# A merged query and key projection, a reordered scan, and a softmax whose exponential takes minus the maximum as its bias

**Profiler page.** The page is one execution under the profiler, slowest core; times in us unless marked ns, Lnnn a source line. Parts: engine busy times, 40 slices in busy tenths (PEclk is TensorE's granted clock), DMA queues, the critical chain, the costliest instruction groups (busy, mean ns, idle before and its releaser), DMA issues.

```text
span 82.5 us, 2896 instructions
## 1 busy us (share of the span) xinstructions
PE 75.7 (92%) x1017; PEld 69.0 (84%) x1017; DVE 57.8 (70%) x272; ACT 55.9 (68%) x220; POOL 33.3 (40%) x81
## 2 busy tenths in 40 slices
PE   6999999999999999999999999999999489999900
PEld 2376789999999999899999999999899379899800
DVE  0363878888788788887888788878888969643500
ACT  4152669898989989899899898998981412222310
POOL 6800445554564465544654556446520022500000
PEclk9999999999999999999999999999999999999995
DMA  0579601115215215211511111111111200049894
GB/s 14 157 207 287 158 5 32 44 35 169 54 32 153 58 43 131 74 45 57 147 35 48 51 40 36 41 48 46 32 47 35 53 8 0 8 127 269 236 258 135
DMA packets 11583, 7.12 MB, mean 86 GB/s; under 512 B 1185, under 2 KB 10658, under 8 KB 11570
## 3 DMA queue, kind: packets, MB, share of 16 engines
q1 hardware_dynamic: 11330, 6.76, 29.3%
q0 software_dynamic: 96, 0.07, 0.5%
q10 hardware_dynamic: 144, 0.13, 0.5%
HBM read 2.76 MB, written 2.10 MB: 59 GB/s over the span
## 4 chain that ended last, share of the span: by engine, by line
PE 87%; ACT 3%; DVE 3%; issue 2%; DVEq 0%; ACTq 0%
PE bank L546 29%; PE bank L534 18%; PE bank L657 9%; PE bank L515 9%; PE bank L644 5%; PE bank L494 5%; PE bank L508 4%; PE bank L636 4%; PE bank L525 2%; DVE bank L378 1%; PE bank L521 1%; ACT hT L273 1%; DVE gz L373 1%; DVE leak_h L368 1%; ACT bank L268 1%
## 5 line engine op out<-in xcount | busy, mean ns | idle before, releaser
L242 POOL TENSOR_TENSOR x1T<-zT,hT 128x128 f32<-128x128 f32 x31 | 14.2, 457 | 26.7 <-ACT hT L273 26.7
L534 PE MATMUL bank<-hT,WhT 128*128 128x64 f32 x124 | 24.3, 278 | 0.4 <-ACT hT L273 0.2
L373 DVE SCALAR_TENSOR_TENSOR gz<-bank,zT 128x64 f32<-128x64 f32 x64 | 14.3, 224 | 10.2 <-ACT bank L268 9.1
L534 PEld LDWEIGHTS bank<-hT,WhT 128*128 128x128 f32 x124 | 18.5, 189 | 1.8 <-ACT hT L273 1.4
L268 ACT ACTIVATE bank<-bank 128x64 f32<-128x64 f32 x64 | 13.7, 215 | 4.1 <-PE bank L534 2.9
L368 DVE TENSOR_TENSOR leak_h<-hT,leak_tile 128x64 f32<-128x64 f32 x62 | 16.2, 262 | 0.0
L273 ACT ACTIVATE hT<-bank 128x64 f32<-128x64 f32 x64 | 14.3, 223 | 2.6 <-DVE bank L378 0.5
L378 DVE TENSOR_TENSOR bank<-leak_h,gz 128x64 f32<-128x64 f32 x64 | 14.9, 233 | 1.1
L279 ACT ACTIVATE q_all<-bank,cols 128x128 f32<-128x128 f32 x32 | 15.0, 480 | 0.0
L237 POOL COPY x_by_group<-x1T 128x128 f32<-128x128 f32 x32 | 13.4, 419 | 3.0 <-DVE x1T L413 1.0
L286 ACT ACTIVATE k_all<-bank,cols 128x128 f32<-128x128 f32 x29 | 14.0, 484 | 0.2
(11 more groups left out here) (78 smaller groups left out, 86.3 us busy)
## 6 DMA issues: line engine op xcount, KB each, us to landing
v_rows<-v_nat SPq DMA_DIRECT2D x32, 64.0 KB
x_nat<-in_x_dram SPq DMA_DIRECT2D x7, 256.0 KB, 3.2
out_dram<-x_nat SPq DMA_DIRECT2D x7, 256.0 KB, 3.0
x_nat<-in_x_dram SPq DMA_DIRECT2D x2, 128.0 KB, 2.8
out_dram<-x_nat SPq DMA_DIRECT2D x2, 128.0 KB, 2.9
W_sb<-in_L_cond_W_dram ACTq DMA_DIRECT2D x1, 128.0 KB, 2.9
wv_sb<-in_L_cond_Wv_dram SPq DMA_DIRECT2D x1, 128.0 KB, 3.1
wq_sb<-in_L_cond_Wq_dram SPq DMA_DIRECT2D x2, 64.0 KB, 3.1
```

The lines of the kernel that those rows point to most:

```text
L242: pool.tensor_tensor(x1T[:, t, :], zT[:, t, :], hT[:, t, :], ALU.add).then_inc(x1_ready, 1)
L373: dve.scalar_tensor_tensor(out=half(gz, c), in0=ps_th[c], scalar=1.0, in1=half(zT[:, t, :], c), op0=ALU.add, op1=ALU.mult).then_inc(gz_rea ...
L534: pe.matmul(of_step(ps_u[c], t), WhT[:, :], half(last, c), start=False, stop=True, skip_group_check=True).then_inc(u_ready[c], 1)
```

**Starting point.**

| | before |
|---|---|
| median of 3 runs | 84.21 us (83.78 to 84.64) |
| profiled execution, own time | 84.31 us |
| its span in the profile | 82.5 us |
| PE (TensorE) busy | 75.7 us, 92% |
| PEld (weight loads) busy | 69.0 us |
| DVE (VectorE) busy | 57.8 us |
| ACT (ScalarE) busy | 55.9 us |
| POOL (GpSimd) busy | 33.3 us |
| chain that ended last | PE 87%, ACT 3%, DVE 3% |

**Reference program.**

```python
# x: (128, 32, 128) = (B, T, D), float32; cond: (128, 128)
def scan(h, z, W, b, alpha):                 # first residual branch
    Wh, Wz = W[:, :D], W[:, D:]
    for t in range(T):
        gate = sigmoid(h @ Wh.T + z[:, t] @ Wz.T + b)
        h = tanh(h * (1 - alpha) + gate * z[:, t])
        hs[:, t] = h
    return hs

x = x + scan(cond, x, W, b, leak_alpha)      # x1 in the kernel

X1e = broadcast(cond over T); X = concat([X1e, x], -1)
Q1 = X1e @ Wq1 + bq1;  K1 = X1e @ Wk1 + bk1
Q2 = x @ Wq2 + bq2;    K2 = x @ Wk2 + bk2
V  = X @ Wv + bv
A  = softmax(Q2 K2^T / sqrt(D)) - alpha * softmax(Q1 K1^T / sqrt(D))
out = x + A @ V                              # per batch element, T x T attention
```

**Change tried.** One matrix of 128 x 128, Wq2 Wk2^T, is made in steps 1 to 3 of the scan (two transposes, three matmuls, two copies). The kernel multiplies x1 by it to get q, in matmuls of two steps at a time, and the scores take x1_by_group itself in the place of k; the k projection and its copies are gone. A bias column goes with q, and a 129th column of v carries the term that is the same for all keys; it is added to the maximum and taken away again. The order of TensorE, ScalarE and VectorE in the scan is new (the state of half 1 follows in its own step, not in the next), the lags are 3, and the small softmax is done in steps 8 to 15 of the scan. In the attention the exponential reads the scores in PSUM, with one instruction for each group of 32 keys and minus the scaled maximum as its bias, so that the subtraction over 128x256 is gone. TensorE does outputs 0 and 1 before the residuals 4 to 8, and ScalarE copies out six parts (before: five), the first of them ahead of its last exponential. The gate's bias is added from its three bfloat16 parts in every step.

The diff, cut to its core (what is left out: declarations of tiles, banks and semaphores, the small softmax's VectorE lines, which move into the scan unchanged):

```diff
-    LAG = 2
+    Q_LAG = 3
+    V_LAG = 3
+    A1_STEP = 8
 
     GI = P // T
...
@@ -233,6 +249,9 @@
                 pool.dma_start(col, v.rearrange("(n a) -> n a", a=1)).then_inc(ld_cols, DMA)
             pool.dma_start(bv_tile[:, :], bv.rearrange("(a n) -> a n", a=1).broadcast_to([B, D])).then_inc(ld_cols, DMA)
 
+            pool.wait_ge(ld_cols, 3 * DMA)
+            pool.tensor_copy(bk_wide[:, :], bk2_col.broadcast_to([D, B])).then_inc(bk_made, 1)
+
             def keep_x1(t):
                 pool.tensor_copy(of_batches(x1_by_group, t), by_place(x1T[:, t, :])).then_inc(x1_kept, 1)
...
@@ -275,15 +294,9 @@
             def keep_q(t):
 
                 act.wait_ge(q_done, t + 1)
-                ps = {T - 2: ps_q_next, T - 1: ps_q_last}.get(t, ps_q)
-                act.activation(of_batches(q_all, t), by_place(ps), ACT.Identity, bias=bq2_col).then_inc(q_kept, 1)
-
-            def keep_k(t):
-
-                if t == 0:
-                    act.wait_ge(ld_cols, 3 * DMA)
-                act.wait_ge(k_done, t + 1)
-                act.activation(of_batches(k_all, t), by_place(ps_k), ACT.Identity, bias=bk2_col).then_inc(k_kept, 1)
+                ps = ps_q_first if t == 0 else ps_q_last if t == T - 1 else ps_q[:, (t - 1) % PAIR * B:][:, 0:B]
+                act.activation(of_batches(q_all, t), by_place(ps), ACT.Identity, bias=qk_sb[:, M_BIAS:M_BIAS + 1]
+                               ).then_inc(q_kept, 1)
 
             z_copy(0)
 
@@ -295,44 +308,57 @@
             act.activation(condT[:, :], ps_w[2], ACT.Copy).then_inc(condT_ready, 1)
 
             for t in range(T):
-                if t >= 1:
-                    state(t - 1, 1)
                 gate(t, 0)
-                if t >= LAG + 1:
-                    keep_k(t - LAG - 1)
+                if t % PAIR == 0 and t >= PAIR and t + PAIR < T:
+                    z_copy(t + PAIR)
+                if t == 3:
+                    act.wait_ge(qk_done, 1)
+                    act.activation(qk_sb[:, :], ps_qk[:, 0:D + 3], ACT.Copy).then_inc(qk_ready, 1)
+                    act.wait_ge(qk_ready, 1)
+                if t % PAIR == 1 and t >= Q_LAG + 2:
+                    keep_q(t - Q_LAG - 1)
                 gate(t, 1)
                 state(t, 0)
-                if t >= LAG + 1:
-                    keep_q(t - LAG - 1)
-                if t % PAIR == 0 and t + PAIR < T:
-                    z_copy(t + PAIR)
-            state(T - 1, 1)
-
-            act.wait_ge(ld_a1, 5 * DMA)
-            act.wait_ge(a1_proj, 1)
-            act.activation(a1_q[:, :], ps_a1[:, 0:B], ACT.Identity, bias=bq1_col).then_inc(a1_q_ready, 1)
-            keep_q(T - LAG - 1)
+                if t == 0:
+                    z_copy(PAIR)
+                if t == 1:
+                    act.wait_ge(wqk_turned, 2)
+                    act.activation(wqkT[:, 0:2 * D], ps_wqk, ACT.Copy).then_inc(wqk_ready, 1)
+                if t == 4:
+                    keep_q(0)
+                if t % PAIR == 1 and t >= Q_LAG + 2:
+                    keep_q(t - Q_LAG)
+                if t == A1_STEP + 1:
+                    act.wait_ge(ld_a1, 5 * DMA)
+                    act.wait_ge(a1_proj, 1)
+                    act.activation(a1_q[:, :], ps_a1[:, 0:B], ACT.Identity, bias=bq1_col).then_inc(a1_q_ready, 1)
+                if t == A1_STEP + 3:
+                    act.wait_ge(a1_step, 2)
+                    act.activation(a1_e[:, :], a1_d[:, :], ACT.Exp, scale=SCALE).then_inc(a1_exp, 1)
+                state(t, 1)
+
+            keep_q(T - 3)
             keep_q(T - 2)
             keep_q(T - 1)
 
-            act.wait_ge(a1_step, 2)
-            act.activation(a1_e[:, :], a1_d[:, :], ACT.Exp, scale=SCALE).then_inc(a1_exp, 1)
-
             def exp(c):
 
-                g = slice(c * GC, (c + 1) * GC)
-                act.wait_ge(dif_ready, c + 1)
-                act.activation(e_sb[:, g, :], s_dif[:, g, :], ACT.Exp, scale=SCALE).then_inc(e_ready, 1)
+                act.wait_ge(off_ready, c + 1)
+                for g in range(c * GC, (c + 1) * GC):
+                    last = act.activation(e_sb[:, g, :], ps_s[c][:, (g - c * GC) * T:(g - c * GC + 1) * T], ACT.Exp,
+                                          scale=SCALE, bias=s_off[:, g:g + 1])
+                last.then_inc(e_ready, 1)
 
             def keep_out(n):
                 act.wait_ge(o_done, n + 1)
                 act.activation(*out_part(n), ACT.Copy).then_inc(o_ready[n], 1)
 
-            for c in range(NCH):
+            for c in range(NCH - 1):
                 exp(c)
-            for n in range(len(OUT_PARTS)):
-                if n in OUT_BY_ACT:
-                    keep_out(n)
+            keep_out(0)
+            exp(NCH - 1)
+            for n in OUT_BY_ACT[1:]:
+                keep_out(n)
 
         @block.vector
         def _(dve):
...
                 scan(t, 0)
+                if t == V_LAG:
+                    dve.wait_ge(qk_ready, 1)
+                    dve.tensor_copy(wv_sb[:, 2 * D:2 * D + 1], qk_sb[:, M_ROW:M_ROW + 1]).then_inc(row_ready, 1)
+                    dve.tensor_copy(cv[:, D:D + 1], qk_sb[:, M_CONST:M_CONST + 1]).then_inc(row_ready, 1)
                 scan(t, 1)
                 if t + 1 < T:
                     leak(t + 1, 0)
-                if t >= LAG:
-                    keep_v(t - LAG)
-                if t == LAG - 1:
+                if t >= V_LAG:
+                    if t == V_LAG:
+                        dve.wait_ge(cv_ready, 1)
+                        dve.wait_ge(row_ready, 2)
+                    keep_v(t - V_LAG)
+                if t == 1:
+                    dve.wait_ge(cv_done, 1)
                     dve.wait_ge(ld_cols, 3 * DMA)
-
-                    dve.wait_ge(cv_done, 1)
-                    dve.tensor_tensor(cv[:, :], ps_v, bv_tile[:, :], ALU.add).then_inc(cv_ready, 1)
-                    dve.wait_ge(cv_ready, 1)
-
-            dve.wait_ge(k_kept, T - LAG - 1)
-            keep_k(T - LAG - 1)
-
+                    dve.tensor_tensor(cv[:, 0:D], ps_v[:, 0:D], bv_tile[:, :], ALU.add).then_inc(cv_ready, 1)
...
+            for t in range(T - V_LAG, T - 1):
+                keep_v(t)
             for c in range(CH):
                 dve.wait_ge(h_ready[c], T)
             dve.tensor_tensor(x1T[:, T - 1, :], zT[:, T - 1, :], hT[:, T - 1, :], ALU.add).then_inc(x1_last_ready, 1)
-
-            dve.wait_ge(a1_q_ready, 1)
-            dve.wait_ge(ld_a1, 5 * DMA)
-            dve.scalar_tensor_tensor(out=a1_prod[:, :], in0=ps_a1[:, B:2 * B], scalar=bk1_col, in1=a1_q[:, :],
-                                     op0=ALU.add, op1=ALU.mult).then_inc(a1_prod_ready, 1)
-            keep_k(T - 2)
-            keep_k(T - 1)
-
-            dve.wait_ge(a1_logits, 1)
-            dve.tensor_reduce(a1_st[:, 0:1], ps_a1[:, 2 * B:2 * B + T], AX.X, ALU.max).then_inc(a1_step, 1)
-            keep_v(T - 2)
-            dve.wait_ge(a1_step, 1)
-            dve.tensor_scalar(a1_d[:, :], ps_a1[:, 2 * B:2 * B + T], a1_st[:, 0:1], None, ALU.subtract
-                              ).then_inc(a1_step, 1)
             keep_v(T - 1)
+            dve.wait_ge(v_kept, T)
+            dve.transpose(row_term[:, :], v_nat[:, :, D]).then_inc(row_ready, 1)
+            dve.wait_ge(row_ready, 3)
+            dve.tensor_scalar(row_scaled[:, :], row_term[:, :], SCALE, None, ALU.mult).then_inc(row_ready, 1)
 
             def scores(c):
                 return ps_s[c][:, 0:GC * T].rearrange("p (g k) -> p g k", k=T)
@@ -434,9 +471,13 @@
                 dve.wait_ge(s_done, c + 1)
                 dve.tensor_reduce(rows(s_max, c), scores(c), AX.X, ALU.max).then_inc(max_ready, 1)
 
-            def shift(c):
+            def offset(c):
                 dve.wait_ge(max_ready, c + 1)
-                dve.tensor_tensor(rows(s_dif, c), scores(c), over_keys(s_max, c), ALU.subtract).then_inc(dif_ready, 1)
+                dve.wait_ge(row_ready, 4)
+                dve.tensor_tensor(rows(s_top, c), rows(s_max, c), rows(row_term, c), ALU.add).then_inc(top_ready, 1)
+                dve.wait_ge(top_ready, c + 1)
+                dve.scalar_tensor_tensor(out=rows(s_off, c), in0=rows(s_top, c), scalar=-SCALE,
+                                         in1=rows(row_scaled, c), op0=ALU.mult, op1=ALU.add).then_inc(off_ready, 1)
 
             def total(c):
                 dve.wait_ge(e_ready, c + 1)
@@ -460,27 +501,18 @@
                 dve.tensor_copy(*out_part(n)).then_inc(o_ready[n], 1)
 
             maximum(0)
-            dve.wait_ge(a1_exp, 1)
-            dve.tensor_reduce(a1_st[:, 1:2], a1_e[:, :], AX.X, ALU.add).then_inc(a1_step, 1)
-            shift(0)
-            dve.wait_ge(a1_step, 3)
-            dve.reciprocal(a1_st[:, 2:3], a1_st[:, 1:2]).then_inc(a1_step, 1)
-            dve.wait_ge(a1_step, 4)
-            dve.tensor_scalar(w_tile[:, :], a1_e[:, :], a1_st[:, 2:3], alpha_col, ALU.mult, ALU.mult
-                              ).then_inc(w_made, 1)
+            offset(0)
             maximum(1)
```

(228 more changed lines are left out.)

43 lines of the change are left out of this document (28 added, 15 removed).

**Predicted.** The scan was taken as bound by TensorE's and ScalarE's program order together with one half's chain. Gains of 4.0 + 0.3 + 0.5 = 4.8 us, with some discount for stalls, gave 79.8 us, range 77.6 to 82.3 us.

**After the run.** New time over old: 1.0068, so slower.

The changed kernel takes 84.59 us (median of 16 runs, 83.67 to 85.11) against 83.97 us (16 runs). The ratio is 1.0068, with a 95% interval of 1.0039 to 1.0097: about 0.6 us slower, where 79.8 us were forecast. The ratios and their intervals leave out executions over 1.5% slower than the fastest of the same kernel.

A forecast was written before the change was run, and what follows sets the result against it.

The forecast's parts named there:

- 4.0 us gained in the scan: Scan: 32 steps times 0.14 us save 4.5 us; merged matrix, its copies and small softmax give back about 0.5 us.
- 0.3 us between scan and attention: After the last state, the small softmax and last k copies go, so 0.3 us less than the 1.96 us before scores.
- 0.5 us in the attention: Attention: outputs start first, but TensorE is nearly full and VectorE and ScalarE have long chains; only about 0.5 us gained.
- some discount: Whole kernel: the 4.8 us sum of gains was reduced for stalls in the new order, giving 79.8 us.
- 1.55 us a step: Scan step after the change, put near 1.55 us because ScalarE's new order leaves room for what remains; 1.69 us before.
- The chain of 1.53 us: Scan, one half: matmul, tanh, two VectorE steps, tanh; 1.53 us between matmuls of its state where nothing holds it up.
- its rival: Attention part of the slower case: 32 small exponentials add about 2 us that outputs wait for; slower by over 1%: 0.03.
- about 1.4 was said: Attention: each chunk's exponential becomes eight instructions of about 0.18 us, 1.4 us where one took about 0.4 us.
- strongest way to a slower kernel: Scan stays near 1.69 us a step, small exponentials add about 2 us, ending at 85.8 us; slower by over 1%: 0.03.

**Why the prediction was wrong.**

The forecast was 79.8 us, from 4.0 us gained in the scan, 0.3 us between scan and attention, and 0.5 us in the attention, with some discount. The changed kernel took 84.59 us against 83.97 us. The step that failed most is the first: the scan took 53.75 us against 54.0, 0.25 us less in place of 4.0.

**The main cause.** The change shortens the undisturbed steps of the scan, from 1.662 to 1.574 us, and then loses more than it gains in four places of its own new order. With the four places mended and the merged projection and the new scan order kept, the kernel took 81.75 us, 2.3% less than the kernel before (ratio 0.9766, interval 0.9669 to 0.9863, from four executions). Singly, by the medians:
- 1.0 us: TensorE waits in step 4 until ScalarE has copied q of step 0, which ScalarE's program has late. Without this wait the kernel took 83.17 us.
- 0.8 us: the attention stage. With it as before the change (the orders of all engines, the subtraction and the large exponentials) the kernel took 83.70 us.
- 0.7 us: TensorE turns the input of steps 4 and 5, whose load lands at 8.2 us, ahead of half 1's work of step 1. With the turning behind that work the kernel took 83.78 us; the intervals just overlap, and the profile shows step 2 starting 0.79 us earlier.
- 0.3 us: VectorE forms x1 of the last step behind two v copies. With x1 first the kernel took 84.04 us; the interval overlaps that of the changed kernel, so a gain is not shown by the times alone.

**The gain of a scan step was taken too large.** The prediction took 1.55 us a step after the change against 1.69 us, 0.14 us less in each of 32 steps. It is 1.574 against 1.662 us, 0.088 us less. The 1.55 was nearly right. The 1.69 was the whole scan divided by its steps, with the start and the one-off waits in it. The chain of 1.53 us, read from one pair of matmuls in the kernel before, was met there already in every other step, so only the longer steps between had anything to gain; they went from 1.77 to 1.61 us. That the steps get shorter came true, but no run separates the missing k from the new order as its cause.

**The one-off work was mis-sized.** 0.5 us was allowed for the merged matrix and the small softmax. In the profile the small softmax alone costs about that: from step 8 to step 12 it takes 6.77 us where four undisturbed steps take 6.30. From step 2 to step 4, where the merged matrix is made, it takes 3.38 us where two undisturbed steps take 3.15. What was not allowed for are the two waits in steps 1 and 4, together 1.7 us. Both can be read in the diff. A wait of an in-order engine holds all that stands behind it, and behind these two stood the state matmuls of the scan. As an estimate from these figures, 32 steps gain 2.8 us, the waits take 1.7, the softmax 0.5 and the matrix 0.2, which leaves 0.4 us; the scan became 0.25 us shorter. The prediction added up busy times per step, and never asked for the first round of each new wait who fulfils it and when.

**Between scan and attention 0.3 us less was expected, and it became 0.89 us more** (1.96 to 2.85 us). The small softmax and the k copies did leave this stretch, but the last x1 was put behind v copies on VectorE, 1.45 us after the last state instead of 0.13. With x1 first again, 2.65 of the 2.85 us remain, since TensorE's own order (a v matmul that waits 0.83 us for a bank, a q pair, another v, dummy matmuls) fills the time. The lag of 3 in place of 2 leaves more of this work for the end; no run varied it.

**In the attention 0.5 us less was expected.** From the first score to the end of the last matmul it took 1.23 us more. Of that, 0.7 us came back behind the last matmul (4.18 to 3.51 us to the end). The likely reason is that the first store starts 1.45 us earlier (at 70.46 us against 71.91); no run varied it alone. The exponential, which the prediction and its rival both priced, is not the cause: with the subtraction and the large exponentials put back and nothing else, the kernel took 84.41 us, the same. Its price was right (eight took 1.53 us where about 1.4 was said), but TensorE's idle time in the stretch hardly changed, 1.48 us against 1.39. The Trainium skill, page "ScalarE: Activation LUTs", section "What ACT_TABLE_LOAD costs", gives an instruction with a bias column about 280 ns and 0.833 ns an element, by an estimate from these figures 307 ns at 32 elements; the trace agrees, with a median of 304 ns.

What changed is TensorE's busy time for the same 544 matmuls: 15.86 us against 14.72. The residuals (128x128) and outputs (32x32) now stand by turns. Calling matmuls of one form in a row a group, each group of residuals costs by the rows 0.15 us and each group of outputs 0.13 us beyond what its matmuls take; the changed kernel has three more groups of each, about 0.9 us. The Trainium skill, page "TensorEngine Tiling (Array Packing)", section Key Properties, says that changing the tiling mode, and not only the tile, drains the engine. The trace agrees for these two forms, though the drain itself is not a row. It shows no such cost for the score matmuls (128x32): 64 of them take 0.69 us from start to start when they stand first (61.73 to 62.42) and 0.70 us behind residuals (63.44 to 64.14):

```profile
62.42 1.09 PE L669 MATMUL bank<-ident,x_by_group 128*128 128x128 f32 x8
...
63.44 0.76 PE L661 MATMUL bank<-x_by_group,q_all 128*32 128x32 f32 x64
64.14 0.66 PE L669 MATMUL bank<-ident,x_by_group 128*128 128x128 f32 x4
```

The prediction saw that the outputs start earlier (5.8 instead of 7.9 us after the first score), and counted the residuals behind them at no extra price. With the subtraction and large exponentials put back, the kernel with the new orders had TensorE busy 15.86 us and the one with the old orders 14.70, so the orders are the cause. That within them it is this alternation rests on the rows of TensorE and on its equal idle time, not on a run of its own.

**The other side.** The prediction's strongest way to a slower kernel was that the scan stays near 1.69 us a step because its semaphore chain sets it, and that the small exponentials cost 2 us. Taken over the whole scan the number did stay (53.75 us, 1.68 us a step), but not for that reason: the undisturbed steps got shorter, and one-off waits took the gain. The exponentials cost the time nothing that the runs can show. The time came out within 1% of the kernel before, which the prediction gave a chance of 0.05, and for reasons that it did not name.

**What to carry to other kernels.**

Before taking a gain per step times the number of steps, take both step lengths from the undisturbed middle, and then read the first and last round of the new order by itself: for every new wait on an in-order engine, which instruction fulfils it, where that one stands in its own program, and what stands behind the wait. Waits of that kind were worth 1.7 us here, as much as 19 steps of the faster scan had gained. Starting a stage's last work earlier is no gain if the same engine must then do work of two forms by turns; compare its busy time for equal counts, not only its idle time.

**What was not expected of the hardware.**

- Alternating 128x128 and 32x32 matmuls costs TensorE, by the starts in the rows, about 0.15 us for each group of the one and 0.13 us for each group of the other: an estimated 0.9 us of the 1.16 us between two kernels with the same 544 matmuls (15.86 against 14.70 us). The mean duration of an output matmul's record is the same before and after the change (269 and 270 ns). Only the starts show it.
- An early start is lost at the first load that is not there yet. In the profiles of five kernels with the scan's order as changed, the first tanh came between 5.58 and 6.61 us, over 1 us apart, and the tanh of step 2 between 9.89 and 10.12 us.
- Once undisturbed, the scan is very regular: from step 13 to step 31 it took 1.574 or 1.575 us a step in each of seven profiles.
